# Linear attention in a hybrid layer stack: decay in four buffers, later copies, moments of x among the projections, state on VectorE

## The diff under test

- `Dg` has four buffers instead of two; the decay of part r waits for the product of the same part one chunk back.
- ACT computes the decay of chunk c first, then copies chunk c - 1's product out (`copy_intra`), and then copies q and k of chunk c + 1. These copies wait, from chunk 3 on, until PE has read the state product of three chunks back, instead of DVE's output of that chunk.
- The moments of the next x and the root that follows move from chunk 0 into the projections (DVE: behind chunk 6 of them). The other pieces come one chunk earlier, except the decay sums on PE and their copies, which stay in chunk 6.
- Both operations of the state update move from POOL to DVE.
- The loop has one iteration fewer; the last but one batch's chunks and the last projections stand behind it.

```diff
--- before.py
+++ after.py
@@ -1347,7 +1347,7 @@
         held = [len(range(j, C, RF)) for j in range(RF)]
         qT = [m.sb(f"qT{j}", [P, 2, P]) for j in range(3)]
         kT = [m.sb(f"kT{j}", [P, 2, 2, P]) for j in range(3)]
-        Dg = [m.sb(f"Dg{j}", [P, G, P]) for j in range(2)]
+        Dg = [m.sb(f"Dg{j}", [P, G, P]) for j in range(HG)]
         Ag = [m.sb(f"Ag{j}", [P, HG, G, P]) for j in range(2)]
         sq = Ag[1][:, :, :, :].rearrange("p r u t -> p (r u t)").rearrange("p (h k) -> p h k", k=HD)
         St = [m.sb(f"St{j}", [P, H, HD]) for j in range(2)]
@@ -1372,7 +1372,7 @@
             if 1 <= c < 1 + len(output):
                 project1 += output[c - 1]
         project1 += tail
-        pieces = {2: prepared[0:2], 3: prepared[2:4], 4: prepared[4:6], 5: prepared[6:7], 6: prepared[7:9]}
+        pieces = {1: prepared[0:2], 2: prepared[2:4], 3: prepared[4:6], 4: prepared[6:7], 6: prepared[7:9]}
 
         def chunk_plan(pieces):
             plan = []
@@ -1394,10 +1394,12 @@
         def run(eng, first, chunks, project, last):
 
             first()
-            project(0, None)
-            with eng.Fori(0, B - 1) as b:
+            project(0, None, True)
+            with eng.Fori(0, B - 2) as b:
                 chunks(b, b)
-                project(b + 1, b)
+                project(b + 1, b, True)
+            chunks(B - 2, B - 2)
+            project(B - 1, B - 2, False)
             chunks(B - 1, Banks.LAST)
             last()
 
@@ -1539,7 +1541,7 @@
                             last = nc.tensor.transpose(bank[:, (2 * n + q) * P:(2 * n + q + 1) * P], src, g.ident[:, :])
                     last.then_inc(banks.full_sem(key, f"T{c}"), 1)
 
-                def project(b, key):
+                def project(b, key, more):
 
                     for c in range(C):
                         pe.wait_ge(e_xT.sem, e_xT.after(b, c // 2))
@@ -1636,13 +1638,13 @@
                                                         v2[:, c * D + q * P:c * D + (q + 1) * P], start=True, stop=True)
                             last.then_inc(banks.full_sem(key, f"U{c}"), 1)
                         if key is not Banks.LAST:
-                            if c in (2, 3):
-                                turn_x(b + 1, key, 2 * c - 4)
-                                turn_x(b + 1, key, 2 * c - 3)
-                            elif c == 4:
+                            if c in (1, 2):
+                                turn_x(b + 1, key, 2 * c - 2)
+                                turn_x(b + 1, key, 2 * c - 1)
+                            elif c == 3:
                                 narrow(b + 1, key, 0)
                                 narrow(b + 1, key, 1)
-                            elif c == 5:
+                            elif c == 4:
                                 turn_z(b + 1, key)
                             elif c == 6:
                                 sum_f(b + 1, key)
@@ -1750,7 +1752,7 @@
                     a.wait_ge(*banks.filled(key, f"T{c}"))
                     bank = banks.of(key, f"T{c}")
                     if c >= 3:
-                        a.wait_ge(e_og.sem, e_og.after(b, c - 3))
+                        a.wait_ge(*banks.filled(key, f"i{c - 3}"))
                     a.activation(qT[c % 3][:, :, :], bank[:, 0:2 * P].rearrange("p (g t) -> p g t", g=2), ACT.Copy).then_inc(e_qT.sem, 1)
                     for e in range(2):
                         ins = a.activation(kT[c % 3][:, e, :, :], bank[:, 2 * P:4 * P].rearrange("p (g t) -> p g t", g=2), ACT.Identity,
@@ -1793,6 +1795,8 @@
                     a.activation(eF[:, :], bank[:, 0:C * H], ACT.Exp).then_inc(e_Ft.sem, 1)
                     a.activation(dec[:, :], bank[:, C * H:2 * C * H], ACT.Exp).then_inc(e_Ft.sem, 1)
                     copies(b, key, 0)
+                    if more:
+                        root(b + 1)
                     a.wait_ge(e_n2.sem, e_n2.after(b, 0))
                     a.activation(nl[:, :], n2h[:, :], ACT.Ln, scale=float(2 ** 20)).then_inc(e_nl.sem, 1)
                     a.wait_ge(e_dF.sem, e_dF.after(b, 0))
@@ -1812,31 +1816,29 @@
 
                     a.wait_ge(e_sF.sem, e_sF.after(b, 0))
                     for c in range(C):
-                        if c + 1 < C:
-                            copies(b, key, c + 1)
                         a.wait_ge(e_Fm.sem, e_Fm.after(b, c))
                         for r in range(HG):
                             n = c * G + r
-                            if n >= 2:
-                                a.wait_ge(e_A.sem, e_A.after(b, n - 2))
+                            if n >= HG:
+                                a.wait_ge(e_A.sem, e_A.after(b, n - HG))
                             else:
                                 a.wait_ge(e_A.sem, e_A.before(b))
                             for u in range(G):
                                 h = HG * u + r
-                                last = a.activation(Dg[r % 2][:, u, :], Fr[c % RF][:, h, :], ACT.Exp, bias=sF[:, c * H + h:c * H + h + 1])
+                                last = a.activation(Dg[r][:, u, :], Fr[c % RF][:, h, :], ACT.Exp, bias=sF[:, c * H + h:c * H + h + 1])
                             last.then_inc(e_D.sem, 1)
-                            if c and r == 1:
-                                copy_intra(c - 1)
+                        if c:
+                            copy_intra(c - 1)
+                        if c + 1 < C:
+                            copies(b, key, c + 1)
                         if key is not Banks.LAST:
-                            if c == 0:
-                                root(b + 1)
-                            elif c in (2, 3):
-                                turned_x(b + 1, key, 2 * c - 4)
-                                turned_x(b + 1, key, 2 * c - 3)
-                            elif c == 4:
+                            if c in (1, 2):
+                                turned_x(b + 1, key, 2 * c - 2)
+                                turned_x(b + 1, key, 2 * c - 1)
+                            elif c == 3:
                                 narrowed(b + 1, key, 0)
                                 narrowed(b + 1, key, 1)
-                            elif c == 5:
+                            elif c == 4:
                                 log_sigmoid(b + 1, key)
                             elif c == 6:
                                 summed_f(b + 1, key)
@@ -1908,27 +1910,10 @@
                         wide = wk[:, c * H:(c + 1) * H].unsqueeze(2).broadcast_to([P, H, HD])
                         p_.tensor_tensor(ktil[c % 2][:, :, :], kh[:, c * H:(c + 1) * H, :], wide, ALU.mult).then_inc(e_kt.sem, 1)
 
-                    def next_state(c):
-
-                        p_.wait_ge(e_st.sem, b * C + c + 2)
-                        p_.sem_inc(s_tick, 1)
-                        p_.tensor_tensor(Sd[:, :, :], St[c % 2][:, :, :], dec[:, c * H:(c + 1) * H].unsqueeze(2).broadcast_to([P, H, HD]),
-                                         ALU.mult).then_inc(e_Sd.sem, 1)
-                        p_.wait_ge(e_Sd.sem, b * e_Sd.per + c + 2)
-                        p_.sem_inc(s_tick, 1)
-                        p_.wait_ge(e_U.sem, b * e_U.per + c + 2)
-                        p_.sem_inc(s_tick, 1)
-                        if c:
-                            bank, before = banks.use(key, f"i{c - 1}")
-                            p_.wait_ge(banks.full[bank], before + 2)
-                            p_.sem_inc(s_tick, 1)
-                        p_.tensor_tensor(St[(c + 1) % 2][:, :, :], Sd[:, :, :], Um[:, :, :], ALU.add).then_inc(e_st.sem, 1)
-
-                    for c in range(C - 1):
-                        weigh_k(c)
-                        if c + 2 < C:
-                            mask(b, c + 2)
-                        next_state(c)
+                    weigh_k(0)
+                    for c in range(C - 2):
+                        weigh_k(c + 1)
+                        mask(b, c + 2)
 
                 run(p_, lambda: None, chunks, project, lambda: None)
 
@@ -2073,6 +2058,8 @@
                             v.wait_ge(e_sq.sem, e_sq.after(b, 3 if c == 5 else 7))
                             v.tensor_reduce(n2[:, some], sq[:, some, :], AX.X, ALU.add).then_inc(t_.sem, 1)
                             t_.count()
+                        if c == 6 and more:
+                            moments(b + 1)
                     v.wait_ge(t_.sem, t_.here() + 1)
                     assert t_.n == PER
 
@@ -2118,7 +2105,7 @@
                             v.wait_ge(*banks.filled(key, f"S{c}{r}"))
                             if c >= 2 and r == 0:
                                 v.wait_ge(e_oT.sem, e_oT.after(b, c - 2))
-                            v.tensor_tensor(Ag[c % 2][:, r, :, :], banks.of(key, f"S{c}{r}")[:, :].rearrange("p (u t) -> p u t", u=G), Dg[r % 2][:, :, :],
+                            v.tensor_tensor(Ag[c % 2][:, r, :, :], banks.of(key, f"S{c}{r}")[:, :].rearrange("p (u t) -> p u t", u=G), Dg[r][:, :, :],
```

(12 more changed lines are left out.)

## What the kernel has to compute

```python
x = x + _L0_attn_b_ref(_layernorm(x, axis=-1), ...)

q = _silu(x @ Wq.T).reshape(b, n, H, HD)          # H = 16 heads of HD = 16
k = _silu(x @ Wk.T).reshape(b, n, H, HD)
v = _silu(x @ Wv.T).reshape(b, n, H, HD)
f = jax.nn.log_sigmoid(x @ Wf.T)
k = k / jnp.maximum(jnp.linalg.norm(k, axis=-1, keepdims=True), EPS_NORM)
# for each token: S = exp(f) * S + k v^T;  o = q S
o = _simple_gla(q, k, v, f).reshape(b, n, d)
gate = jax.nn.sigmoid(x @ Wg1.T @ Wg2.T)
o = o * gate
...                                                # layer norm of o, times ln_w
return o @ Wo.T
```

## The kernel as it stood

| what | us |
|---|---|
| median of 3 runs | 3735.67 (3735.53 to 3735.9) |
| profiled execution, its own time | 3729.67 |
| its span in the trace | 3727.9 |
| busy in the span: PE / DVE / ACT / POOL | 2950.2 / 1784.3 / 1730.8 / 1597.1 |

### Profiler output for the unedited kernel

How to read it: one execution, slowest core, us unless ns; L and a number is a source line. 1 busy time by engine, 2 the same in 40 slices (tenths; PEclk the granted TensorE clock), 3 DMA queues, 4 the chain that set the end, 5 groups by cost and what they waited for, 6 DMA issues and landing times. The chain is left out here.

```text
span 3727.9 us, 49550 instructions
## 1 busy us (share of the span) xinstructions
PE 2950.2 (79%) x16692; PEld 2191.7 (59%) x16692; DVE 1784.3 (48%) x2682; ACT 1730.8 (46%) x3829; POOL 1597.1 (43%) x1408
## 2 busy tenths in 40 slices
PE   4888888888744999999557757766767465999998
PEld 2444444444444888888344544544545464888887
DVE  7999999999931101010255555555555431010100
ACT  5888888888643111111254554554555443111111
POOL 4988998889624111111153343443444333111111
PEclk7999999999955999999767878778778756999999
DMA  4662222222145211220231331322412235112210
GB/s 147 176 178 69 74 69 70 73 74 70 57 144 208 87 68 66 103 80 14 78 109 62 105 103 59 114 87 64 126 60 81 82 136 192 69 66 103 80 65 17
DMA packets 162078, 343.20 MB, mean 92 GB/s; under 512 B 16711, under 2 KB 110346, under 8 KB 153632
## 3 DMA queue, kind: packets, MB, share of 16 engines
q1 hardware_dynamic: 142656, 289.04, 23.8%
q0 software_dynamic: 17920, 50.50, 3.8%
q10 hardware_dynamic: 1248, 0.31, 0.0%
HBM read 228.87 MB, written 115.12 MB: 92 GB/s over the span
## 5 line engine op out<-in xcount | busy, mean ns | idle before, releaser
L660 POOL TENSOR_TENSOR ssm_hh<-ssm_hh,ssm_crep 128x1024 f32<-128x1024 f32 x256 | 605.3, 2367 | 123.5 <-DVE ssm_hh L821 118.9
L821 DVE TENSOR_TENSOR_SCAN ssm_hh<-ssm_Ad,ssm_slot 128x1024 f32<-128x1024 f32 x256 | 584.3, 2282 | 20.6 <-DVE ssm_slot L815 0.5
L398 PE MATMUL ssm_yps<-ssm_hh,ssm_diag 128*128 128x512 f32 x1024 | 503.7, 597 | 12.5 <-POOL ssm_hh L660 12.4
L534 ACT ACTIVATE ssm_vT<-ssm_xn,ssm_BT 128x256 f32<-128x256 f32 x960 | 407.5, 495 | 0.0
L388 PEld LDWEIGHTS ssm_slot<-g_ident,ssm_vT 128*128 128x128 f32 x2048 | 231.6, 142 | 291.8 <-DVE ssm_hh L821 142.0
L1873 POOL TENSOR_TENSOR gla_Fr<-gla_Fr,gla_later 128x512 f32<-128x512 f32 x256 | 320.7, 1284 | 126.5 <-DMA gla_Fr<-gla_frow 126.4
L388 PE MATMUL ssm_slot<-g_ident,ssm_vT 128*128 128x128 f32 x2048 | 298.8, 280 | 90.6 <-DVE ssm_hh L821 58.6
L524 ACT ACTIVATE ssm_Ad<-ssm_delta,ssm_negA 128x1024 f32<-128x1024 f32 x256 | 293.8, 1148 | 136.5 <-DVE ssm_hh L821 128.2
L1172 ACT ACTIVATE f1e_h<-f1e_psH 128x512 f32<-128x512 f32 x160 | 95.5, 597 | 494.1 <-PE f1e_psH L1140 494.1
L1172 ACT ACTIVATE f2e_h<-f2e_psH 128x512 f32<-128x512 f32 x160 | 95.5, 597 | 493.8 <-PE f2e_psH L1140 493.8
L1826 ACT ACTIVATE gla_Dg<-gla_Fr,gla_sF 128x128 f32<-128x128 f32 x1024 | 312.3, 388 | 23.4 <-ACT gla_kT L1756 12.3
(11 more groups left out here) (320 smaller groups left out, 4847.9 us busy)
## 6 DMA issues: line engine op xcount, KB each, us to landing
ssm_crep<-ssm_crows SPq DMA_DIRECT2D x128, 512.0 KB, 3.7
gla_Fr<-gla_frow SPq DMA_DIRECT2D x64, 1024.0 KB, 4.7
slots<-g_zero SPq DMA_DIRECT2D x54, 771.0 KB, 9.3
f1e_rows<-slots SPq DMA_DIRECT2D x40, 514.0 KB, 10.2
f2e_rows<-slots SPq DMA_DIRECT2D x40, 514.0 KB, 10.4
f1w<-in_W SPq DMA_DIRECT2D x16, 1024.0 KB, 7.8
f2w<-in_W SPq DMA_DIRECT2D x16, 1024.0 KB, 7.7
g_xres<-in_x SPq DMA_DIRECT2D x8, 1024.0 KB, 11.8
```

Of the source, the lines that this page charges most:

```text
L398: last = nc.tensor.matmul(yps[:, c, h * HALF:(h + 1) * HALF], diag[:, k, :], hh[t % RING][:, h * HALF:(h + 1) * HALF], start=(n == 0), sto ...
L534: ins = a.activation(vT[N % 2][:, q, :], xn[b % 2][:, q, :], ACT.Copy, scale=BT[b % 2][:, q % 2, q // 2, n:n + 1])
L660: p_.tensor_tensor(hh[t % RING][:, :], hh[t % RING][:, :], crep[N % 3][:, :], ALU.mult).then_inc(s_hc, 1)
L821: v.tensor_tensor_scan(hh[t % RING][:, :], Ad[t % 3][:, :], slot[t % 2][:, :], 0.0, ALU.mult, ALU.add).then_inc(s_h, 1)
```

## Forecast, written ahead of the run

The prediction took the linear attention's chunks to be bound by waits between ACT and DVE, with no engine full. Savings of 12.5 us in each of seven batches and 7 in the last make 95 us: 3641 us, between 3597 and 3690.

## Measured

Faster: a run takes 4.3% less time than it did.

The changed kernel takes 3576.01 us (median of 4 runs, 3566.64 to 3577.76) against 3735.6 us before: the ratio is 0.9571, 95% interval 0.9552 to 0.9590. It is 159.6 us faster, where 95 us were forecast.

The account below looks back on a forecast made before the run.

Parts of the forecast that it names:

- a ring between ACT and DVE: Linear attention's chunks: ACT stands still 2.3 us for DVE's last output before copying q and k; one round takes 10.35 us.
- the sum's terms: Savings and costs by stage of the linear attention: 12.5 us in each of seven batches, 7 us in the last.
- the last batch, once: Last of the eight batches of the linear attention: 7 us less.
- The stop by the decay sums in chunk 6: Chunk 6 of a batch: the decay sums that stop it come a chunk earlier, 2 us less.
- The length of a chunk once DVE sets the pace: Steady chunks: DVE needs 8.3 us, taken as 9.0 to 9.3; some 1.2 us less for each of six, 7 us.
- The mask's toll: DVE in the chunks: POOL's mask holds back some operations, a tiny one taking 1.27 us beside it against 0.16.
- The moments: Chunk 0: ACT waits 10.4 us for the next x's moments; moving them out gives about 8 us less.
- The cost in the projections: Projections, PE busy 37 of 40 us: moments placed near their end cost about 2.5 us.
- PE's own work: Chunks: PE's sum of some 7.5 us, plus transposes and sums for the next batch, takes back another 2 us.
- The strongest way to a slower time: Chunks: state operations on DVE wait for POOL's mask each time, DVE needs 12 us, total 3790 us; slower 0.04.

## Review

### Why the prediction was right in direction and too small

**The main cause of the gain** is that two sets of waits in the chunks of the linear attention went, each worth over 100 us by itself. With only ScalarE's part changed (four decay buffers, and copies of q and k behind the decay that wait on TensorE and not on VectorE's output) the kernel was 107.7 us faster; with only the moments, the other pieces and the loop changed it was 114.0 us faster; with both 187.5 us. The third part, the state update on VectorE, costs: with it back on GpSimd the kernel took 3542.92 us instead of 3576.01. The three make the 159.6 us. No run separates the buffers, the order of the copies and their wait, nor the loop from the pieces.

**The forecast that chunks were bound by a ring between ACT and DVE** was right. Before, DVE waited for the decay, and ACT for DVE's last output before it copied q and k. Waits of DVE and of ACT over the linear attention before the change (us in total, times, longest):

```profile
DVE gla_Ag L2121 <- ACT gla_Dg L1826: 261.7, 187, 6.2
```

```profile
ACT gla_qT L1754 <- DVE gla_gt L2110: 143.6, 40, 7.8
```

and after it:

```profile
DVE gla_Ag L2108 <- ACT gla_Dg L1828: 18.6, 44, 1.8
```

**What failed is the size of the sum's terms.** The waits were the right ones, but the forecast was 12.5 us a batch and 20.5 were measured. Means of the seven batches with pieces, from DVE's timeline of the profiled executions (`sF` is the scale that DVE writes ahead of a batch's first chunk; a chunk runs from its first product `Ag` to that of the next):

| part of a batch | forecast | measured |
|---|---|---|
| from `sF` to the end of chunk 0 | 8 us less | 8.8 us less |
| chunks 1 to 5 and 7 | 7 us less, 2 us back for PE | 7.2 us less |
| chunk 6 | 2 us less | 5.1 us less |
| projections | 2.5 us more | 0.6 us more |
| the last batch, once | 7 us less | 12.2 us less |

The largest miss is chunk 6, 3.1 us in each of seven batches, some 22 us. The six other chunks miss by 2.2 us a batch (15 us), the projections by 1.9 (13 us), the start of a batch with chunk 0 by 0.8 (6 us), the last batch by 5.2 us once. The later first `sF` takes 3.3 us back. The pieces moved across the chunks' borders, so a row tells where time went and not which edit took it.

**The stop by the decay sums in chunk 6** was sized at 2 us and is about 4: with DVE's two small decay operations alone back in chunk 6, chunk 6 took 12.8 us instead of 8.5, PE waited for them 35.9 us in seven times, and the kernel took 25.6 us more. The kernel before took 13.6 us in that chunk.

**The length of a chunk once DVE sets the pace** was mis-sized too. It was forecast at 9.0 to 9.3 us (8.3 us of DVE's operations with their waits, though the terms named add to 8.2, and about 1 us for GpSimd's mask), so "some 1.2 us less for each of six chunks". The last batch, which has no pieces, shows both parts. Its middle chunks went from 10.0 us to 7.8 where the mask runs beside them and to 7.0 where it doesn't, which is 2.2 to 3 us less. Timeline after the change, DVE, first a chunk beside the mask, then one without:

```profile
2754.71 0.67 DVE L2108 TENSOR_TENSOR gla_Ag<-gla_bank,gla_Dg 128x512 f32<-128x512 f32 x1
2755.60 0.69 DVE L2108 TENSOR_TENSOR gla_Ag<-gla_bank,gla_Dg 128x512 f32<-128x512 f32 x1 [0.22 <-DVE gla_Ag L2108]
...
2760.04 0.73 DVE L2126 TENSOR_TENSOR gla_St<-gla_th 128x256 f32<-128x256 f32 x1
...
2761.24 0.94 DVE L2097 SCALAR_TENSOR_TENSOR gla_gt<-gla_gt,gla_th 128x256 f32<-128x256 f32 x1
...
2770.41 0.67 DVE L2108 TENSOR_TENSOR gla_Ag<-gla_bank,gla_Dg 128x512 f32<-128x512 f32 x1
...
2775.74 0.42 DVE L2126 TENSOR_TENSOR gla_St<-gla_th 128x256 f32<-128x256 f32 x1
...
2776.64 0.42 DVE L2097 SCALAR_TENSOR_TENSOR gla_gt<-gla_gt,gla_th 128x256 f32<-128x256 f32 x1
2777.10 0.43 DVE L2099 BATCH_NORM_STATS2 gla_bst<-gla_gt 128x6 f32<-128x256 f32 x1
2777.45 0.67 DVE L2108 TENSOR_TENSOR gla_Ag<-gla_bank,gla_Dg 128x512 f32<-128x512 f32 x1
```

The mask's toll, 0.3 us on the new state and 0.5 us on the gated output, is 0.8 us and was sized about right. The 8.3 us were not: they are 7.0. A product takes 0.9 us from start to start here and not 1.0, the two state operations 0.8 us and not 1.1, and the output 1.4 us and not 1.7. Within the loop the products stand 1.0 us apart, and chunks 2 and 5 took 8.1 and 7.8 us on average. That the six chunks of the loop still came out near the forecast 7 us is luck: chunks 2 and 5 gave 3.7 and 2.3 us, while chunks 3 and 4 together grew by 1.2 us.

**The start of a batch** wasn't in the sum: the decay of chunk 0 now begins ahead of the copies for chunk 1, and the first product comes 3.5 us behind the scale `sF` instead of 6.4, on average.

**The moments** (8 us less in chunk 0): chunk 0 went from 16.6 to 10.7 us on average, although the inverse root and four normalisations moved into it; with the earlier start that makes 8.8, so the 8 is near for other reasons than the moments alone. Their own worth in the changed kernel is small: with the moments alone back in chunk 0 it took 10.5 us more, where 8 us in each of seven batches, less what the projections give back, would be about 50. In the changed kernel the next four normalisations fall beside the mask. Timeline after the change, DVE and POOL, two of the four:

```profile
2011.88 1.32 POOL L1875 TENSOR_TENSOR gla_Fr<-gla_Fr,gla_later 128x512 f32<-128x512 f32 x1
2012.00 1.35 DVE L1974 TENSOR_SCALAR gla_xn<-g_xres,g_mean,g_rstd 128x256 f32 x1
...
2013.15 1.31 POOL L1875 TENSOR_TENSOR gla_Fr<-gla_Fr,gla_later 128x512 f32<-128x512 f32 x1
2013.27 1.35 DVE L1974 TENSOR_SCALAR gla_xn<-g_xres,g_mean,g_rstd 128x256 f32 x1
```

Each DVE operation starts 0.12 us after one of POOL's has started and ends 0.15 us after it has ended, 1.35 us instead of the 0.40 us that the quickest of this group took. The four together took 5.18 us, and their mean over all batches rose from 599 to 1134 ns. With the moments back in chunk 0 the four began 0.9 us ahead of the mask and took 2.33 us. So a part of what the moments gave was lost to the mask.

The Trainium skill, page SBUF — State Buffer, section "SBUF: two separate sides", says that GpSimd and certain VectorE operations take turns at a shared pair of ports: "The shared pair is an **exclusive lock**, not a bandwidth split". The trace agrees: 1.35 us beside the mask, ending 0.15 us after it, against 0.40 us.

**The cost in the projections**, forecast at 2.5 us, is 0.6 us on average: DVE had idle time there, and the moments took 4.3 us instead of 8.4, with no mask beside them.

**PE's own work** was to take 2 us back. Something did, but not PE's work: chunks 3 and 4, which hold the narrow projections and the turning of the decay's input, take 10.3 and 11.9 us on average after the change, where they took 10.4 and 10.5, and PE is idle for part of both. In the second batch of the trace, which begins at 1992 us, it is busy 7.5 us of chunk 3's 9.4 and 7.7 us of chunk 4's 11.1. It waits for ACT, whose copies of q and k now stand behind the decay and free a bank only then. PE's waits ahead of the turning in chunk 4 (us in total, times, longest; `ACTq` is ACT's sequencer, here as it frees the bank):

```profile
PE gla_bank L1496 <- ACTq L1763: 23.4, 7, 3.4
```

Right behind it, in the same batch, DVE waits 1.7 us for PE's transposed product and 1.2 us for the next scores. PE's waits that end with this release of a bank come to 118 us over the linear attention, where they came to 12 us before; DVE's waits for the transposed product come to 42.8 us (37.1 before). How much of that lengthens the chunks no run separates.

**The strongest way to a slower time**, the state operations waiting for the mask each time (3790 us), did not come, but its direction is real: that part of the change costs 28 to 33 us. What of it is DVE's longer chunk and what the shifted normalisations (882 ns on average with the state on GpSimd, 1134 ns with it on VectorE) the runs do not separate.

### What to carry to other kernels

When two engines wait for each other by turns, look for a wait on the last output of a chunk where only an earlier reader matters; a wait on that reader, copies behind the decay and enough buffers to run one chunk ahead freed 108 us alone here, and 68 us measured by putting them back. Put each part of a change back and also try it alone: two parts alone gave 108 and 114 us and together 187.5, so 34 us are what either one gains. Add a forecast up by stage over all batches and not from one: here one batch gave 8.9 us for a chunk whose mean was 10.7, and two errors inside one term cancelled. Work that moves between VectorE and GpSimd, or only in time beside the other's long operations, can change its own duration threefold (0.40 and 1.35 us here), so choose its place by what the other engine does then.

### What the runs showed of the hardware

TensorE's granted clock rose from 0.78 to 0.84 as the waits went, with the same matmuls. The whole loop of seven batches, before and after (start:end and length, then busy us of PE, PEld, DVE, ACT and POOL; the clock is the third number from the end):

```profile
1861.00:2869.00 1008.00, 700.50 (x5870) 500.48 (x5870) 549.99 (x1144) 518.50 (x1485) 417.45 (x432) 0.78 0.28 88
```

```profile
1865.00:2729.00 864.00, 671.62 (x5870) 483.06 (x5870) 592.43 (x1226) 514.47 (x1484) 362.08 (x334) 0.84 0.33 102
```

The same 5870 matmuls took 29 us less. A group of 32 score products takes 2.09 us where the granted clock is 0.50 and 1.17 us where it is 1.00. Before, TensorE was busy 69% of this stretch, after 78%; with the state update on GpSimd as well it was 78% of 839 us, at a clock of 0.87. How much of the gain comes through the clock no run here separates.
